# A separate lane for scaling, products, projection and store, and three order tables in a two-layer kernel on one core

## The diff under test

The flow `glob` is split. It keeps values and similarities; a new flow `mix`, with semaphores of its own and its own lane `v`, has the scaling of the values, the product, the copy of a pair of heads (`o`), projection, gate and store. All `mix` steps of a sample now belong to the iteration two after it (shift -2), also the first scaling and product, which stood in the iteration before. The copy `x1` moves from lane `g` to lane `v`. One order table becomes three: `first` orders iterations 0 and 1 together, `middle` one iteration (2 to 15), `last` iterations 16 and 17 together, with the experts in it. The transpose of sample 1's input waits on the first norm's step instead of on an absent sample. The instructions themselves and the buffers stay; waits on glob steps that became mix steps are renamed. The diff is cut to its core, the renamed waits and the `mix` parts of DVE and POOL are left out.

```diff
 
 def glob_steps():
+    sims = [("sim", w, j) for w in range(H1) for j in range(4)]
+    return [("values", n) for n in range(2 * NT)], sims[:4 * FIRST], sims[4 * FIRST:]
+
+
+def mix_steps():
     s = []
-    for w in range(H1 + 1):
-        for j in range(4):
-            if w < H1:
-                s += [("sim", w, j)]
-            if w and j == 0:
-                s += [("scale_v", w - 1)]
-            if w and j == 1:
-                s += [("av", w - 1)]
-            if w and w % 2 == 0:
-                p = w // 2 - 1
-                s += {2: [("o", p)]}.get(j, [])
-    half = s.index(("sim", FIRST, 0))
-    values = [("values", n) for n in range(2 * NT)]
-    return values, s[:half], s[half:] + [("proj",), ("gate",), ("store",)]
+    for w in range(H1):
+        s += [("scale_v", w), ("av", w)]
+        if w % 2:
+            s += [("o", w // 2)]
+    return s + [("proj",), ("gate",), ("store",)]
 
...
 GLOB_MARKS = {
     "values": {"pe": ["p"], "act": ["v"]},
     "sim": {"pe": ["s"], "dve": ["max"], "act": ["e"]},
+}
+MIX_MARKS = {
     "scale_v": {"dve": ["r"], "pool": ["v"]},
     "av": {"pe": ["o"]},
     "o": {"act": ["t"]},
@@ -247,52 +245,80 @@
     "post0": post_steps(0),
     "post1": post_steps(1),
     "glob": sum(glob_steps(), []),
+    "mix": mix_steps(),
     "keep0": [("x0",)],
     "keep1": [("x1",)],
     "expert": expert_steps(),
 }
 MARKS = {"pre": PRE_MARKS, "gru": GRU_MARKS, "qkv0": QKV_MARKS, "qkv1": QKV_MARKS, "attn0": ATTN_MARKS, "attn1": ATTN_MARKS, "head0": HEAD_MARKS, "head1": HEAD_MARKS, "post0": POST_MARKS,
-         "post1": POST_MARKS, "glob": GLOB_MARKS, "keep0": KEEP_MARKS, "keep1": KEEP_MARKS, "expert": EXPERT_MARKS}
+         "post1": POST_MARKS, "glob": GLOB_MARKS, "mix": MIX_MARKS, "keep0": KEEP_MARKS, "keep1": KEEP_MARKS, "expert": EXPERT_MARKS}
 
 
 def lane(flow, shift, steps):
     return [(flow, shift, s) for s in steps]
 
 
-def lanes():
+def lanes(phase, i):
 
 
     values, first, second = glob_steps()
-    return {
+    parts = {
         "p": lane("qkv1", -1, STEPS["qkv1"]) + lane("qkv0", 0, STEPS["qkv0"]),
         "q": lane("attn1", -1, STEPS["attn1"]) + lane("attn0", 0, STEPS["attn0"]),
         "r": lane("head1", -1, STEPS["head1"]) + lane("head0", 0, STEPS["head0"]) + lane("post0", 0, STEPS["post0"]),
         "s": lane("pre", 0, STEPS["pre"]) + lane("gru", -1, STEPS["gru"]) + lane("post1", -1, STEPS["post1"])
         + lane("keep0", 0, [("x0",)]),
-        "x": lane("expert", -B - 1, STEPS["expert"][:-1]),
-        "g": lane("glob", -2, second) + lane("keep1", -1, [("x1",)]) + lane("glob", -1, values + first),
+        "g": lane("glob", -2, second) + lane("glob", -1, values + first),
+        "v": lane("mix", -2, STEPS["mix"]) + lane("keep1", -1, [("x1",)]),
     }
+    turns = {"first": (0, 1), "middle": (i,), "last": (B, B + 1)}[phase]
+    out = {k: [(flow, n + shift, s) for n in turns for flow, shift, s in v if 0 <= n + shift < B] for k, v in parts.items()}
+    if phase == "last":
+        out["x"] = [("expert", 0, s) for s in STEPS["expert"][:-1]]
+    return out
 
 
 
 
 ORDER = {
-    "pe": ("3xsgpsxgp8xg4x2gp2xsgxgp28xp4xps2gpspgpxspq3g4xgxpgxqsgqxpsgprpqsp3gpgrqrp3grqxrpgrqr2grpqg2xgxpqgrp"
-           "gqgxprgqpr2gpsgrqprgp3g2r2pgrgpqp2gpqs2grqsgpgpgrpq2gspsgxqpsr2gsrgpqrsprgsgrq2gqgsgprqgpr3gqgrgs2gr"
-           "gqsrgq3rsrsrsrgs3r3g4r15g"),
-    "act": ("2xsp2gps2gsgp4x2pgs3pg3p2gpxs2g2s2qgqgpg2pqg2pqgp2gpsrg2qgpgq2ps2gxrqgp2qgpgqgspgqpgqrqgpg2pgp2gqp2g"
-            "rps2pgpqp3g2qs2gqpspsp2g2pgsgqsgp2qpr2spq3gpgprg2q2gqpsgpsgq3gq2gsr2gq2s2x2qgr4s3r3srs3r17g"),
-    "dve": ("xp4x2gs3g2p3x3g17x2s2psps2g2s3gqsgp2sp2gs3xgpxsqg2sr2g2p2grp2grsrgrpq2gsgrp2gr2gqgrspgxp2grgrg2p2gxr"
-            "p3grqsgx2psgr2gpgsgsx2gq2gxr3pgrsgrsr3gpqs2g2s2grg2sgr3gqrgs3gr2x2s2rs2r2srsrsrg3s4r9g"),
-    "pool": ("gpg2psgs2pgspgs2p2gpg2pgp2g3pgpgsgs3g"),
+    "first": {
+        "pe": ("4s11pqpqprp2qprpq2rq2pq3rqrpqpq2rq3rqs12rps2ps3p2s3pq2p2qspr2pq2psrsqprpr2qr2pqpqrpqp2rsrpqpqrp3r3p2"
+               "qr2p3rq2pspqs2psr3srqpspsqrsqprqrqrp2rq2sq3rqs2rsrsrg2rgsg6rgr12g"),
+        "act": ("5s13pqpqpqpqpqpqrqpq3pqr2qpqp2qr2q8rsp2s12ps4q2s6pq3pqr2qspqpsqpqsqprpspqp2qpr2pqpq2pqprpq2pq2p3sp2s"
+                "pq2sqpq2prqsqsp2qrqpq2sqsr2q3srsg2rsr3s4r15g"),
+        "dve": ("3s8pqpq2r3prqrp2rq14rp3s2ps2psp2sq3p3srq2s2prs2psprq2srsrqprp2r2prprqr2prspsq2s2r3p3sp2sqsrs3rqs2r2s"
+                "2rsr3s3rs2r3s4r8g"),
+        "pool": ("s11psps3psps8p2sv"),
+    },
+    "middle": {
+        "pe": ("sgpgpsp2vgsgpg2pgsvgps2psp2gqp3gvs2gqrq2pspqsp2gqp2r2g2vrp2gqp3rgqr2gpqvgprqpgqgprgqpvrqsp2grprgpv2g"
+               "rpr2gprpqpvgpgqsgrqgpspvgqgpgsrpsr2gsqpvrqpgsrsprgsgqv2gqsrpqgrgpvgrgqgrsgrgvgsqrvq2rs2rsrsrvs4rgrgv"
+               "rgr13g"),
+        "act": ("s2psp2gpsgpsgpvpgpg3pgp2gsg2s2gqp3q3p2gpvqp2gsgr2qg2pqpgpsgrgqvgp2qpgqgpsgqp2q2gq2prpvgp2gp2gpr2psp2"
+                "gqpg2qgspvpgspsq2g2pgsgqsrp2qsgs2pq2gpvp2g3q2grpsqgsgp2gvgqgrs2g2s3qsr2svs3r3srs3rgv15g"),
+        "dve": ("pv2gsv2p3g2svg2pspsg2s2gqpvgs2g2spsgpgvsq2sr2gr2pv2gprgs2rgpgvq2grprgsvgqgrspgp2grvg2pr2grpgvgrqsgpg"
+                "psgrgvpsgs2gvqrg2pgprsrgsgvgqspgrgsvsgsrgs2grvgrqgs2gvr2s2rs2r2srs2r4sv3r4gr4g"),
+        "pool": ("2vpv2psvs2pvsv3pvsvpvpv2p2v3pvpvs3vs"),
+    },
+    "last": {
+        "pe": ("s2pspsp2g2pvs3pq2pv3gpqpgprqgsqgrpsgpvgqgrgpvgqprgrqvrgqr3grgqgvr2pgsr2gqgvgr2grqgv2grqrvr2gr4gsgvsg"
+               "vs2gs2gsgsv2sgs3gvsgsgv3gs2gs2gs2g2vgsgvg3xvx2g4x3gx2gx2gx3gxvgv2xg4xgxgxvg4xgxg3xg8xgvg5x2g2xgxv2g5"
+               "xg2xgx2gv4x2g2xgx2gv3gxg2vgx4gxgv2gx2gv4gx2gv2gxgv4gv4g4v"),
+        "act": ("6ps3ps3p2gpqgs2pg2q3gq3pgvq2gp2qprgsgvqpgpsqs2gqr2gq2gq2p2gv2gq2gr3g2qgvqgr2gs4gsv2s2gs2gsg2sv3gsgs3"
+                "g3s4gsvg2s2gs3g2svsgs2gx11gvx3gvgx4gxgx5gvx4gx4gv7gvx7gv10gv4gx2gx2gv2g2v"),
+        "dve": ("p2sv2pg2s3psgvq2ps2gs2gsgprqsrgv2s2pgv2gp2gvgrsq2rp3gsgvrgsgrgr2gvgq3gvgrgrgvr2gr2gsgvgs2gv2s2gv2gsg"
+                "4s2gsvs2gsgv2s5gsgsgvsgsv2sx2sv6gx2g2xvxgv3g4xv4g4xv4x6gxv3x2gvgxg3x4gvg2xgx2gxv2gv5gv5gv4gv2g2xgxvx"
+                "3gxv4gx2gvx2g2v"),
+        "pool": ("vpspvps2pvpsvpsvp8vs20v"),
+    },
 }
 
 
-def merged(engine):
-
-    left = {k: iter([x for x in v if engine in MARKS[x[0]][x[2][0]]]) for k, v in lanes().items()}
+def merged(engine, phase, i):
+
+    left = {k: iter([x for x in v if engine in MARKS[x[0]][x[2][0]]]) for k, v in lanes(phase, i).items()}
     count, steps = "", []
-    for c in ORDER[engine]:
+    for c in ORDER[phase][engine]:
         if c.isdigit():
             count += c
         else:
...
             for f in flows.values():
                 if name in f.sem:
                     eng.sem_inc(f.sem[name], f.per[name])
-            for i in range(-1, B + 2):
-                for flow, shift, s in merged(name):
-                    b = i + shift
-                    if name in MARKS[flow][s[0]] and (b == 0 if flow == "expert" else 0 <= b < B):
-                        does[flow](b, s)
+            for phase, i in (("first", 0), *(("middle", n) for n in range(2, B)), ("last", B)):
+                for flow, b, s in merged(name, phase, i):
+                    does[flow](b, s)
 
 
         @block.tensor
...
             def pre_does(b, s):
                 if s[0] == "x":
                     pe.wait_ge(x_loaded, b * 16 + 16)
-                    need(pe, post[1], "dve", b - 2, ("qk", 3), "r")
+                    if b == 1:
+                        need(pe, pre, "dve", 0, ("rstd", "in"), "n2")
+                    else:
+                        need(pe, post[1], "dve", b - 2, ("qk", 3), "r")
                     for t in range(NT):
                         last = pe.transpose(bank_d[:, P * t:P * t + P], xin[:, t, :], ident)
                     last.then_inc(pre.sem["pe"], 1)
...
                     else:
                         need(pe, glob, "act", b, ("values", 2 * NT - 2 + c), "v")
                     mm(s_bank[c % 2][:], ks[:, g % 2, par, P * m:P * m + P], qs[:, g % 2, par, :]).then_inc(GE, 1)
-                elif kind == "av":
+
+            def mix_does(b, s):
+                kind, GE = s[0], mix.sem["pe"]
+                if kind == "av":
                     w = s[1]
                     if w % 2 == 0:
                         if w:
-                            need(pe, glob, "act", b, ("o", w // 2 - 1), "t")
+                            need(pe, mix, "act", b, ("o", w // 2 - 1), "t")
                         else:
-                            need(pe, glob, "act", b - 1, ("store",), "t")
-                    need(pe, glob, "pool", b, ("scale_v", w), "v")
+                            need(pe, mix, "act", b - 1, ("store",), "t")
+                    need(pe, mix, "pool", b, ("scale_v", w), "v")
                     for j in range(4):
                         last = mm(o_bank[V1 * (j % 2):V1 * (j % 2) + V1, :], vsc[:, w % 2, j, :], ex[:, w % 2, j, :],
```

(55 more changed lines are left out.)

## The computation

```python
xn = layernorm(x)
s = recurrence(xn)                       # "gru"
g = silu(two_local_layers(xn))           # qkv, attn, head, post, for l = 0, 1
x = x + s * g
xn = layernorm(x)
# block 1, s: 16 heads, key size 16, value size 64; softmax over the query axis
q, k, v = (einsum('bnd,hkd->bnhk', xn, w) for w in (query_proj, key_proj, value_proj))
attn = softmax(einsum('bnkh,bmhk->bnhm', q, k) / 4, axis=1)
s = einsum('bnhv,dhv->bnd', einsum('bnhm,bmhv->bnhv', attn, v), output_proj)
# block 1, f: the first 512 tokens of the flattened input go through 8 experts, 2 per token
g = silu(expert_mix(xn) + bias)
x = x + s * g
```

## Where the time went without the edit

| quantity | value |
|---|---|
| median of 3 runs | 3660.54 us (3658.41 to 3660.62) |
| the profiled execution's own time | 3663.09 us |
| its span | 3661.3 us |
| TensorE (PE) busy | 3026.1 us, 83% |
| VectorE (DVE) busy | 2466.6 us, 67% |
| ScalarE (ACT) busy | 2551.7 us, 70% |
| GpSimd (POOL) busy | 922.2 us, 25% |
| chain that ended last | PE 45%, DVE 28%, ACT 19%, issue 5% |
| granted clock of the run | 0.937 |

### Its profile

How to read it: one execution, slowest core, us unless ns; L and a number is a source line. 1 busy time by engine, 2 the same in 40 slices (tenths; PEclk the granted TensorE clock), 3 DMA queues, 4 the chain that set the end, 5 groups by cost and what they waited for, 6 DMA issues and landing times.

```text
span 3661.3 us, 54935 instructions
## 1 busy us (share of the span) xinstructions
PE 3026.1 (83%) x20144; PEld 1454.9 (40%) x20144; DVE 2466.6 (67%) x4573; ACT 2551.7 (70%) x5722; POOL 922.2 (25%) x685
## 2 busy tenths in 40 slices
PE   4677897989888897979889897988889798988776
PEld 2343443434344343524344343534434343433242
DVE  3465867768685877768586776868586776857313
ACT  2466777868686777868677786868677786857444
POOL 1131323223131323313132322323132322312000
PEclk9889998999999999999999999999999998989887
DMA  2001010010101001010101001010101001011200
GB/s 71 3 1 51 18 51 17 14 58 19 58 14 51 21 31 41 14 58 18 54 18 51 21 25 47 14 58 19 54 18 47 21 14 55 19 51 36 83 9 16
DMA packets 113448, 122.78 MB, mean 34 GB/s; under 512 B 13426, under 2 KB 86684, under 8 KB 113180
## 3 DMA queue, kind: packets, MB, share of 16 engines
q1 hardware_dynamic: 113180, 119.26, 10.2%
HBM read 64.70 MB, written 54.53 MB: 33 GB/s over the span
## 4 chain that ended last, share of the span: by engine, by line
PE 45%; DVE 28%; ACT 19%; issue 5%; POOL 2%; SPq 1%; DMA 0%; DVEq 0%; POOLq 0%; ACTq 0%
PE pb L587 19%; PE o_bank L587 11%; PE s L587 6%; DVE nmax L1307 5%; PE e L587 5%; ACT ex L1033 5%; PE e L677 2%; DVE stat L1204 2%; ACT scratch L966 2%; DVE scratch L1213 2%; ACT mlp_h L990 1%; PE pb L731 1%; DVE scratch L1211 1%; DVE scratch L1245 1%; DVE stat L1233 1%
## 5 line engine op out<-in xcount | busy, mean ns | idle before, releaser
L1307 DVE TENSOR_REDUCE nmax<-s 128x1 f32<-128x512 f32 x1024 | 686.6, 684 | 404.1 <-PE s L587 398.3
L1033 ACT ACTIVATE ex<-s,nmax 128x512 f32<-128x512 f32 x1024 | 701.0, 686 | 253.0 <-DVE nmax L1307 218.9
L587 PE MATMUL o_bank<-ex,vsc 128*64 128x512 f32 x2048 | 542.0, 653 | 68.3 <-POOL vsc L1441 53.9
L587 PE MATMUL e<-wqkv,hsh 128*128 128x512 f32 x768 | 432.0, 645 | 85.4 <-ACT scratch L933 68.4
L1402 POOL TENSOR_TENSOR scratch<-scratch 128x1024 f32<-128x1024 f32 x128 | 304.6, 2379 | 768.8 <-DVE scratch L1214 599.7
L587 PE MATMUL s<-qs,ks 96*128 96x512 bf16 x1024 | 387.3, 404 | 121.1 <-ACT ex L1033 112.2
L1441 POOL TENSOR_TENSOR vsc<-vrow,rinv 128x256 f32<-128x256 f32 x256 | 167.6, 655 | 1114.6 <-DVE rinv L1315 770.4
L966 ACT ACTIVATE scratch<-pb,stat 128x128 f32<-128x128 f32 x1024 | 292.3, 375 | 88.6 <-DVE stat L1233 88.6
L1407 POOL TENSOR_TENSOR scratch<-scratch,stat 128x1024 f32<-128x1024 f32 x128 | 243.5, 1902 | 367.5 <-DVE stat L1226 367.5
L587 PEld LDWEIGHTS s<-qs,ks 96*128 96x128 bf16 x1024 | 92.2, 98 | 475.7 <-ACT ex L1033 239.3
L587 PEld LDWEIGHTS o_bank<-ex,vsc 128*64 128x64 f32 x2048 | 135.8, 145 | 341.1 <-issue 233.5
(11 more groups left out here) (196 smaller groups left out, 5746.5 us busy)
## 6 DMA issues: line engine op xcount, KB each, us to landing
parts_store<-side SPq DMA_DIRECT2D x64, 384.0 KB, 2.6
qs<-parts_store SPq DMA_DIRECT2D x128, 192.0 KB, 2.7
ks<-parts_store SPq DMA_DIRECT2D x128, 192.0 KB, 3.2
parts_store<-side SPq DMA_DIRECT2D x64, 256.0 KB, 3.0
parts_store<-side SPq DMA_DIRECT2D x64, 128.0 KB, 2.8
xin<-in_L_attn_x SPq DMA_DIRECT2D x16, 256.0 KB, 3.6
out<-o1T SPq DMA_DIRECT2D x16, 256.0 KB, 4.0
wqkv<-in_L_ffn_wqkv SPq DMA_DIRECT2D x1, 1536.0 KB
```

What stands on the lines that cost most here:

```text
L587: return pe.matmul(o, l, r, start=start, stop=stop, skip_group_check=True)
L1033: A(ex[:, w % 2, j, :], s_bank[c % 2][:], ACT.Exp, bias=nmax[:, c % 8:c % 8 + 1], accum_out=rsum[:, w % 2, j:j + 1]).then_inc(GA, 1)
L1307: V.tensor_reduce(nmax[:, c % 8:c % 8 + 1], s_bank[c % 2][:], X, ALU.max, negate=True).then_inc(GV, 1)
```

## On the chip

Run time went down by 2.9%.

The kernel takes 3556.31 us, median of 4 runs (3553.1 to 3557.62), against 3660.58 us before (3658.41 to 3661.5, 4 runs): a ratio of 0.9714, 95% interval 0.9702 to 0.9726, or 104.3 us less. The two profiled spans, 3661.3 and 3551.3 us, differ by 110.0 us.

A forecast was written before the change was run, and what follows sets the result against it. The prediction took the engines' order, not a single engine's work, to set TensorE's idle time. Tail -30, fill -10 and middle -17 gave 3660.5 - 57 = 3603 us, with 3545 to 3650 us in 8 of 10 cases.

The forecast's parts named there:

- short waits in which one in-order engine stands in front of another: In the middle of the run, claimed to make up TensorE's idle 29 us in 200.
- This term of the sum: Middle iterations: scaling and products may slip behind later similarities; 1.2 us of 201.5 in each of 14 gives -17 us.
- The slip of scaling and products: Middle iterations: scaling and products may now come behind later similarities, taken as 1.2 us per iteration.
- The last two iterations: End of the run: one joint table spreads expert and similarity steps over both iterations; about 37 us possible, -30 taken.
- the gaps: Last two iterations: with one table for all iterations, gaps stay where the missing samples' steps stood.
- TensorE's busy share: Last two iterations: 0.69 brought to the middle's 0.85 would save about 37 us of the last 200.
- the low granted clock: Last two iterations: clock of 0.72 to 0.81, given with dependency as reason to take -30 instead of about 37 us.
- The first two iterations: Start of the run: TensorE's slack is 34 us, but one sample's layers follow each other; -10 us taken.
- the slack of TensorE: Start of the run: 99.0 of 150 us busy would fit in 116 us, a slack of 34.
- The way to the other side: Middle table: exponentials of window 2 wait for their buffer, 4 us more per iteration, about 3677 us; slower 0.09.
- The period: Whole run: starts of consecutive samples lie (3063.3 - 40.1)/15 = 201.5 us apart.

## Afterwards

### Why the prediction was right in direction and too small in size

**The main cause: the new middle table, -75.5 us of -104.3.** With the new table in iterations 2 to 15 alone, and the old order at both ends, the kernel took 3583.6 us against 3659.0 before. In the whole change each of these 14 iterations became 5.0 us shorter (-69.7): TensorE's busy time stayed at 179 us per iteration and its idle time fell from 29.2 to 23.9 us. The prediction named this source, short waits in which one in-order engine stands in front of another, and said that scaling and products could slip behind later similarities. It gave that 1.2 us per iteration, -17 us; it was 5.0 us by the traces, -70. This term of the sum is what failed most. It had no row behind its 1.2 us.

The slip of scaling and products that it named accounts for part: the matmuls' wait for scaled values fell by 2.0 us per iteration (23.7 to 3.8 us in ten; 53.9 to 12.2 in the whole run). More fell in the local layers, whose steps the prediction did not count: the query and key products' wait for ScalarE's copy by 2.8 us per iteration (37.3 to 9.5 in ten), the wait of the attention's transposes for the exponential by 3.2 us (36.7 to 4.3). Against that, the similarities waited 1.7 us more for the exponential, and other matmuls of the local attention 1.9 us more for VectorE's scaling of its output. The 5.0 us are the net of a new placement of all lanes.

**How far the later products explain it.** In this table the products are needed where they stand. With six of a sample's sixteen products moved back towards the old places, five of them directly behind the second similarity of the next head as in the old order, and nothing else moved, the kernel took 3673.3 us, 117.0 more, which is more than the change had gained. The wait for scaled values was back at 7.4 us per iteration (6.3 before, 1.1 after, weight loads and matmuls added). That is a finding about this table: other steps were placed around the late products, and TensorE now also waited 1.9 us per iteration for VectorE in the local layers, where it had not waited in the kernel after. But late products are not enough. With scaling, products and copies alone moved to their new places in the old table the kernel took 3848.6 us, 189.5 more than before, and ScalarE waited 77.2 us in 2400 for products to release a buffer of exponentials. The wait for scaled values did not fall either; it rose from 53.9 to 89.3 us. The gain belongs to the new placement of all steps, the later products among them. Whether a freshly made table that keeps the old fixed order of similarities, scaling and products would have gained as much was not tried and stays open, so the share that the separate lane itself made possible is not shown.

**The last two iterations: expected -30, measured -40.7 alone and -47.3 by the traces.** The direction held, and so did the gaps as a reason. The gaps of the old order were there, and the expert work now runs closer together with the similarities of the last sample: 36 exponentials of it came after the last expert's gelu before, 27 after the change, and from that gelu to the end it took 84 and then 53 us. The prediction had TensorE's busy share rise to 0.85. It rose only from 0.75 to 0.77 (291.5 of 390 us, 265.3 of 343): of the 47 us, 20.8 are idle time and 26.2 busy time. The prediction put the low granted clock on the side of what could not be won back, and that was the wrong way round. The same matmuls took 291.5 us busy before and 265.3 after, at a granted clock of 0.83 and 0.91. The products behind the last expert show it one by one, in the stretches 3577 to 3661 us before and 3498 to 3552 us after:

```profile
L587 PE MATMUL o_bank<-ex,vsc x78: 592/1061/1116, 3576.2 to 3647.0; 128*64 128x512 f32 x78
```

```profile
L611 PE MATMUL o_bank<-ex,vsc x56: 592/593/1116, 3504.2 to 3537.2; 128*64 128x512 f32 x56
```

The median one took 1061 ns before, near the level of 1.2 GHz (1116), and 593 ns after, the level of 2.4 GHz. The granted clock of those stretches was 0.76 and 0.92, with TensorE busy 56.6 of 84 us and 37.2 of 53. The Trainium skill, "TensorE: Matmul & The Clock Gate", section "What's actually happening", has the gate at one of these two levels and sets it by how busy the array has been. The durations at 592 and 1116 ns agree. The Trainium skill, "Perfetto Trace Analysis", section "Optimization Strategy", says that interleaving regimes whose most-contended engine differs may help. Here TensorE is the busiest in both (36.6 of 50 us among the experts, 56.6 of the 84 us behind them), and laying them beside each other still gave 40.7 us.

**The first two iterations: expected -10, measured +7.0 by the traces.** The prediction counted the slack of TensorE as if a joint order could use part of it. It also said itself that the layers of one sample follow each other, and that is what held: the second sample's input was transposed at 49 us instead of 156, but the third sample's, which waits for the whole block 0 of the first, at 361.2 instead of 354.2. TensorE idled 105.5 us from 38 to 361 after and 97.7 from 40 to 354 before. The medians do not isolate it: the new middle alone and the new last alone add up to -116.2 us, 12 more than the whole change gave, but 7.5 us of the middle's own lay in the last two iterations, and with the new last order they are not gained a second time (343.8 us with it alone, 342.9 in the whole change). Which step of the new first table costs this was not tried.

**The way to the other side.** The prediction feared that with the first scaling and product of a sample at the head of the next iteration the exponentials would wait for their buffer, 4 us more in each. Neither the trace before nor the one after shows an exponential waiting for a product between 600 and 3000 us, and with this move in them the iterations became 5.0 us shorter. The move back was not tried as a whole. With the product of head 0 alone moved to the end of the iteration before, and its scaling left behind, the kernel took 3606.1 us, 49.7 more, or 3.4 us per iteration; that prices a product ahead of its scaling, not the old order.

**The period.** The prediction took 201.5 us as the distance of consecutive samples, first to last divided by 15. The first sample is followed by the second after 116 us only (40.1 and 156.4), which pulls that mean down; from sample 2 on the distance is 208.35 us. It carried no term of the sum by itself.

The sum was -10 - 17 - 30 = -57 us; by the traces it was +7.0 - 69.7 - 47.3 = -110.0, and -104.3 by the medians. That the time still fell inside the range of 3545 to 3650 us is partly luck: the two gains were undersized by 53 and 17 us, and the loss at the start offset 17 of that. With the forecast gain at the start the kernel would have come out near 3539 us.

### What to carry to other kernels

When several in-order engines are interleaved by tables, the idle time of the busiest engine per iteration is the budget, and the groups' idle column names the waits: here 29.2 us, of which the matmuls' wait for scaled values was 2.4, and two waits of the local layers were 3.7 each. A step that waits cannot be priced by its own wait alone; six products moved earlier alone cost 117.0 us, of which the matmuls' own wait for scaled values was 33.6 (12.2 to 45.8 in the whole run), so a table is judged as a whole and by a run. A drain deserves an order of its own where two kinds of work can overlap (-40.7 us with that order alone), and a denser drain ran at a higher granted clock (0.91 instead of 0.83). An order of its own for the first two iterations, where the layers of one sample follow each other, cost 7.0 us by the traces.

### What the runs showed that was not expected

Moving the matmuls of a single head by two similarities, across an iteration's border, cost 3.4 us per iteration. Six heads' products moved by one to three similarities cost 8.1 us, and both moves together 14.7, more than their sum of 11.5 (49.7, 117.0 and 205.8 us by the times).

With only products, scaling and the copies of head pairs late in the old table, TensorE's busy time for the same matmuls rose from 179.0 to 187.1 us per iteration, and the granted clock fell from 0.96 to 0.92:

```profile
792.00:3010.70 2218.70, 1870.61 (x12281) 882.20 (x12360) 1532.20 (x2801) 1565.43 (x3540) 580.39 (x420) 0.92 0.10 32
```

Of the 13.6 us that an iteration became longer (221.87 against 208.23 in these ten), 8.1 us are matmuls that ran slower and 5.6 us idle time, so more was lost in busy time at the lower granted clock than in the waits themselves. Before, TensorE's longest waits for exponentials and for scaled values were 1.2 and 1.7 us; in this run they were 4.6 and 5.0 us. No run separates these long waits as the cause of the lower clock.
